# A transformer block on one core: loads moved ahead, turned blocks stored and read in one piece each, TensorE's start and end rearranged

### What is the reference?

```python
def _layernorm(x, axis=-1, eps=1e-05):
    m = jnp.mean(x, axis=axis, keepdims=True)
    v = jnp.var(x, axis=axis, keepdims=True)
    return (x - m) / jnp.sqrt(v + eps)

def attn(x, Wq, bq, Wk, bk, Wv, bv):
    Q = jnp.einsum('bsd,ed->bse', x, Wq) + bq
    K = jnp.einsum('bsd,ed->bse', x, Wk) + bk
    V = jnp.einsum('bsd,ed->bse', x, Wv) + bv
    scores = jnp.einsum('bse,bte->bst', Q, K) / x.shape[-1] ** 0.5
    return jnp.einsum('bst,bte->bse', jax.nn.softmax(scores, axis=-1), V)

def ffn(x, w_gate, w_up, w_down):      # int32 weights, (384, 128), (384, 128), (128, 384)
    wg, wu, wd = (w.astype(x.dtype) / 127.0 for w in (w_gate, w_up, w_down))
    gate = jnp.einsum('bsd,hd->bsh', x, wg)
    up = jnp.einsum('bsd,hd->bsh', x, wu)
    return jnp.einsum('bsh,dh->bsd', jax.nn.silu(gate) * up, wd)

x = x + _layernorm(attn(_layernorm(x), ...))          # x: (16, 256, 128)
x = x + _layernorm(ffn(_layernorm(x), ...))
```

### Which lines change?

- The dummy products at TensorE's start are 16 with 64 columns in place of 9 with 128.
- `load_xT(1)` and the gate/up weights are issued ahead of the first `spread_rstd`, and `load_xT(2)` and the down weights ahead of the third.
- TensorE transposes the first tile of sequence 0 as soon as that tile is normalised.
- `turn_blocks` writes the blocks with one DMA in place of four and puts them in order in the read. The feed-forward input then has its 128 features in another order, so the gate/up weights are given in that order and `normalise2` writes macro tiles 0 to 2 in it.
- In the last residual of macro tile `NM - 2`, the variance add for the next macro tile comes ahead of tile 2 instead of tile 3.
- At the end of the first branch TensorE waits for the last mean squares.

```diff
--- before.py
+++ after.py
@@ -207,6 +207,7 @@
 
         xn2_ready = sem("xn2_ready")
         xn2_turned_ready = sem("xn2_turned_ready")
+        first_tile_ready = sem("first_tile_ready")
         blocks_ready = sem("blocks_ready")
         blocks_stored = sem("blocks_stored")
         xn2T_landed = [sem("xn2T_landed0"), sem("xn2T_landed1")]
@@ -345,27 +346,25 @@
             for n in range(1, len(X_LOADS)):
                 load_x(n)
             load_xT(0)
+            load_xT(1)
+            sp.dma_start(wguT_int[:], wguT_in).then_inc(wgu_loaded, 16)
             spread_rstd(0)
             spread_rstd(1)
-            load_xT(1)
-            sp.dma_start(wguT_int[:], wguT_in).then_inc(wgu_loaded, 16)
-            spread_rstd(2)
             load_xT(2)
             sp.dma_start(wdT_int[:], wdT_in).then_inc(wd_loaded, 16)
-            for g in range(3, len(FAR_GROUPS)):
+            for g in range(2, len(FAR_GROUPS)):
                 spread_rstd(g)
 
             def turn_blocks(m, u):
 
                 sp.wait_ge(blocks_ready, m - TURNED + 1)
-                row = xn2_rows[m - TURNED]
-                for b in range(P // Q):
-                    sp.dma_start(row.rearrange("(c q) (b e) -> b q c e", q=Q, b=P // Q)[b],
-                                 xn2_blocks[b * Q:(b + 1) * Q, u].rearrange("q c k e -> q c (k e)")).then_inc(blocks_stored, 16)
-                sp.wait_ge(blocks_stored, (m - TURNED + 1) * 64)
+                rows = xn2_rows[m - TURNED]
+                sp.dma_start(rows, xn2_blocks[:, u].rearrange("p c k e -> p (c k e)")).then_inc(blocks_stored, 16)
+                sp.wait_ge(blocks_stored, (m - TURNED + 1) * 16)
                 if m >= TURNED + 2:
                     sp.wait_ge(xn2T_ready, m - 1)
-                sp.dma_start(xn2T_all[:, u], row).then_inc(xn2T_landed[u], 16)
+                sp.dma_start(xn2T_all[:, u].rearrange("d (b f) -> d b f", b=P // Q),
+                             rows.rearrange("(b q) (c f) -> (q c) b f", b=P // Q, c=D // Q)).then_inc(xn2T_landed[u], 16)
 
             def store(m, u):
                 if added_tiles(m):
@@ -791,6 +790,8 @@
                 for j in tiles_of_step:
                     last = nc.vector.tensor_scalar(xn[:, u, j], x_sb[:, bass.ds(b * J + j, 1), :], mv1[:, u, j, 0:1],
                                                    rstd_all[:, u, LN1, j:j + 1], ALU.subtract, ALU.mult)
+                    if isinstance(b, int) and b == 0 and j == 0:
+                        last.then_inc(first_tile_ready, 1)
                 if J - 1 in tiles_of_step:
                     last.then_inc(xn_ready, 1)
 
@@ -886,9 +887,14 @@
                 elif m >= 3:
                     dve.wait_ge(xn2T_ps, m - 2)
                 for k in range(FK):
-                    t = bass.ds(m * FK + k, 1)
-                    last = nc.vector.tensor_scalar(xn2[:, m % 3, k:k + 1], x1_sb[:, t, :], neg_mean[:, t], rstd2[:, t],
-                                                   ALU.add, ALU.mult)
+                    t = m * FK + k
+                    to = xn2[:, m % 3, k]
+                    if m < TURNED:
+                        to = to.rearrange("p (q c) -> p c q", q=Q)
+                    else:
+                        to = to.rearrange("p (c q) -> p c q", q=Q)
+                    last = nc.vector.tensor_scalar(to, x1_sb[:, t].rearrange("p (c q) -> p c q", q=Q), neg_mean[:, t:t + 1],
+                                                   rstd2[:, t:t + 1], ALU.add, ALU.mult)
                 last.then_inc(xn2_ready if m < TURNED else xn2_turned_ready, 1)
 
             def transpose_blocks(m, u):
@@ -897,7 +903,7 @@
                     return
                 dve.wait_ge(xn2_turned_ready, m - TURNED + 1)
                 if m >= TURNED + 2:
-                    dve.wait_ge(blocks_stored, (m - 1 - TURNED) * 64)
+                    dve.wait_ge(blocks_stored, (m - 1 - TURNED) * 16)
                 nc.vector.transpose(xn2_blocks[:, u].rearrange("p c k e -> p k c e"),
                                     xn2[:, m % 3].rearrange("p k (c e) -> p k c e", e=Q)).then_inc(blocks_ready, 1)
 
@@ -943,7 +949,7 @@
                     for k in half:
                         if k in added_tiles(m):
                             continue
-                        if m == NM - 2 and k == FK - 1:
+                        if m == NM - 2 and k == FK - 2:
                             last_variances(NM - 1, 1 - u, (0,))
                         last = nc.vector.scalar_tensor_tensor(
                             y_out[:, m % 3, k:k + 1], y_tile(m, u, k).unsqueeze(1), rs_y[:, u, k:k + 1],
@@ -1044,13 +1050,14 @@
 
         @block.tensor
         def _(pe):
-            WARM_UP = 9
+            WARM_UP = 16
+            WARM_COLS = 64
 
 
             def projection_weights():
                 pe.wait_ge(warm_ready, 1)
                 for _ in range(WARM_UP):
-                    nc.tensor.matmul(bank_p[:, 0:P], warm_tile[:], warm_tile[:], start=True, stop=True)
+                    nc.tensor.matmul(bank_p[:, 0:WARM_COLS], warm_tile[:], warm_tile[:, 0:WARM_COLS], start=True, stop=True)
                 pe.wait_ge(const_ready, 10)
                 wq, wk, wv = (w_cen[:, n, 0:D] for n in range(3))
                 pe.wait_ge(bias_scaled, 2)
@@ -1079,10 +1086,14 @@
 
                 if not runs(b, NB) or is_far(b):
                     return
-                pe.wait_ge(xn_ready, b + 1)
                 if b >= 1:
+                    pe.wait_ge(xn_ready, b + 1)
                     pe.wait_ge(xnT_ready, b)
+                else:
+                    pe.wait_ge(first_tile_ready, 1)
                 for j in range(J):
+                    if b == 0 and j == 1:
+                        pe.wait_ge(xn_ready, 1)
                     last = nc.tensor.transpose(bank_t[:, j * P:(j + 1) * P], xn[:, u, j], ident[:])
                 last.then_inc(xnT_ps, 1)
 
@@ -1238,6 +1249,8 @@
             with pe.If(lo_used == 0):
                 seam_b(exact_hi=True)
                 run_phase_b(pe, partial(step_b, exact_hi=True))
+
+                pe.wait_ge(ms_y_ready, parts_before(NM - 1) + len(halves(NM - 1)))
             with pe.Else():
                 seam_b(exact_hi=False)
                 run_phase_b(pe, partial(step_b, exact_hi=False))
@@ -1260,7 +1273,8 @@
     given["L0_attn_Wqkv"] = np.stack([np.asarray(inputs["L0_attn_" + w]) for w in ("Wq", "Wk", "Wv")], 1)
     given["L0_attn_bqkv"] = np.stack([np.asarray(inputs["L0_attn_" + b]) for b in ("bq", "bk", "bv")], 1)
     w_down = np.asarray(inputs["L0_ffn_w_down"])
-    given["L0_ffn_w_gate_upT"] = np.stack([np.asarray(inputs["L0_ffn_w_gate"]).T, np.asarray(inputs["L0_ffn_w_up"]).T], 1)
+    gate_up = np.stack([np.asarray(inputs["L0_ffn_w_gate"]).T, np.asarray(inputs["L0_ffn_w_up"]).T], 1)
+    given["L0_ffn_w_gate_upT"] = gate_up.reshape(-1, 32, *gate_up.shape[1:]).swapaxes(0, 1).reshape(gate_up.shape)
     given["L0_ffn_w_downT"] = w_down.T.reshape(-1, 128, w_down.shape[0]).transpose(1, 0, 2)
     for name in given:
         a = np.ascontiguousarray(given[name])
```

### Where does the old version spend its time?

How to read it: one execution, slowest core, us unless ns; L and a number is a source line. 1 busy time by engine, 2 the same in 40 slices (tenths; PEclk the granted TensorE clock), 3 DMA queues, 4 the chain that set the end, 5 groups by cost and what they waited for, 6 DMA issues and landing times.

```text
span 113.7 us, 2467 instructions
## 1 busy us (share of the span) xinstructions
PE 104.5 (92%) x691; PEld 93.2 (82%) x691; DVE 89.4 (79%) x287; ACT 84.5 (74%) x320; POOL 57.3 (50%) x125
## 2 busy tenths in 40 slices
PE   6979999996999999999999999999999999999900
PEld 6868799995788999999997768898989898989900
DVE  0798995738789899899989989989999964737360
ACT  5533787994889999898989999867676757586510
POOL 4373656360887869554336118852433323342860
PEclk9999999999999999999999999999999999999999
DMA  2897005487582320320000033033536342502241
GB/s 87 269 337 253 3 0 41 21 136 274 49 297 22 81 80 13 49 46 3 6 0 0 0 92 92 6 81 108 157 103 190 106 138 66 169 3 90 98 137 53
DMA packets 10846, 10.67 MB, mean 94 GB/s; under 512 B 1872, under 2 KB 9040, under 8 KB 10832
## 3 DMA queue, kind: packets, MB, share of 16 engines
q1 hardware_dynamic: 10544, 10.24, 34.1%
q10 hardware_dynamic: 288, 0.26, 0.7%
HBM read 7.08 MB, written 3.42 MB: 92 GB/s over the span
## 4 chain that ended last, share of the span: by engine, by line
PE 33%; DMA 23%; DVE 17%; ACT 7%; POOL 7%; issue 6%; SPq 4%; POOLq 0%; DVEq 0%; ACTq 0%
DMA rstd_rows<-rstd_far 7%; DMA rstd_bc<-rstd_rows 7%; PE bank_o L1140 6%; DVE xn L890 6%; DMA xn_rows<-xn_blocks 4%; SPq L363 4%; PE bank_k L1116 4%; PE bank_q L1097 3%; PE bank_v L1103 3%; PE bank_p L1129 3%; DVE xn_blocks L901 3%; DMA xn2T_all<-xn_rows 2%; PE bank_p L1195 2%; DMA x_sb<-in_L_attn_x 2%; POOL rs_y L483 2%
## 5 line engine op out<-in xcount | busy, mean ns | idle before, releaser
L465 POOL TENSOR_TENSOR rstd_all<-var_all,minus_half 128x4 f32<-128x4 f32 (+1 forms) x23 | 21.8, 949 | 6.8 <-ACT square_o L537 2.9
L1140 PE MATMUL bank_o<-cv,pT 128*128 128x129 f32 x128 | 17.9, 282 | 0.5 <-ACT pT L575 0.4
L1140 PEld LDWEIGHTS bank_o<-cv,pT 128*128 128x128 f32 x128 | 15.5, 191 | 1.5 <-ACT pT L575 1.5
L548 ACT ACTIVATE square_x<-x_sb,neg_mean 128x128 f32<-128x128 f32 x32 | 12.5, 401 | 0.0
L1195 PEld LDWEIGHTS bank_o<-wdT,hid 128*128 128x128 f32 x96 | 11.8, 191 | 0.6
L486 POOL TENSOR_TENSOR y_out<-y_out,x_sb 128x256 f32<-128x256 f32 x6 | 4.4, 729 | 15.5 <-ACT y_out L618 15.5
L1195 PE MATMUL bank_o<-wdT,hid 128*128 128x128 f32 x96 | 11.8, 275 | 0.0
L575 ACT ACTIVATE pT<-bank_p 128x512 f32<-128x512 f32 x16 | 9.6, 598 | 2.4 <-PE bank_p L1129 2.4
L1097 PE MATMUL bank_q<-xnT,wqk_bias 128*128 128x256 f32 x32 | 9.9, 390 | 1.2 <-DVE xnT L809 0.9
L1195 PEld LDWEIGHTS bank_p<-wdT,hid 128*128 128x128 f32 x84 | 10.4, 192 | 0.5
L919 DVE SCALAR_TENSOR_TENSOR hid<-silu_g,bank_k 128x512 f32<-128x512 f32 x12 | 8.2, 685 | 3.1 <-ACT silu_g L627 3.0
(11 more groups left out here) (131 smaller groups left out, 273.2 us busy)
## 6 DMA issues: line engine op xcount, KB each, us to landing
x_sb<-in_L_attn_x SPq DMA_DIRECT2D x3, 512.0 KB, 6.2
out_x<-y_out SPq DMA_DIRECT2D x6, 256.0 KB, 2.6
rstd_bc<-rstd_rows SPq DMA_DIRECT2D x5, 256.0 KB, 4.2
xn_rows<-xn_blocks SPq DMA_DIRECT2D x20, 64.0 KB, 1.8
xn2T_all<-xn_rows SPq DMA_DIRECT2D x5, 256.0 KB, 2.7
xT_sb<-in_L_attn_xT SPq DMA_DIRECT2D x2, 512.0 KB, 5.5
xT_sb<-in_L_attn_xT SPq DMA_DIRECT2D x1, 384.0 KB, 7.5
wguT_int<-in_L_ffn_w_gate_upT SPq DMA_DIRECT2D x1, 384.0 KB, 6.3
```

The source lines that it names most:

```text
L465: nc.gpsimd.tensor_tensor(rstd, var, minus_half[:, 0:var.shape[1]], ALU.pow).then_inc(rstd_ready, 1)
L548: last = nc.scalar.activation(square_x[:, u, j:j + 1], x1_sb[:, t, :], ACT.Square, bias=neg_mean[:, t], accum_out=ssq_x[:, u, j:j + 1])
L1140: last = nc.tensor.matmul(bank_o[u][:, j * (D + 1):(j + 1) * (D + 1)], pT[:, u, t, j * P:(j + 1) * P], cv[:, u, t, 1:D + 2], start=(t == 0 ...
```

### How long did it take before?

| what | value |
| --- | --- |
| time, median of 3 runs | 116.55 us (116.3 to 116.83) |
| profiled execution: its own time, its span | 115.46 us, 113.7 us |
| TensorE busy (matmul) | 104.5 us, 92% of the span |
| VectorE, ScalarE, GpSimd busy | 89.4, 84.5, 57.3 us |
| TensorE busy in 0 to 11 us | 7.91 us |
| TensorE busy in 11 to 25, 25 to 30, 30 to 40, 40 to 57, 57 to 70, 70 to 107 us | 14.00, 3.98, 9.58, 17.00, 12.75, 37.00 us |
| TensorE's waits of 25 to 35 us | 0.91 us for xnT (sequence 6), 0.23 us for pT (at 31.59 us) |
| dummy products at the start | 18 passes in 3.81 us, from 1.05 us |
| second rstd broadcast | issued at 21.18 us; VectorE, waiting for it, went on at 26.09 us |
| DMA share of 16 engines in 8 to 11, 11 to 15, 15 to 20, 20 to 30 us | 0.84, 0.01, 0.36, 0.57 |
| issue of the first rstd store; its landing | 14.34 us; 2.52 us later |
| granted TensorE clock | 1.00 to 107 us, 0.99 after |

### Did it help?

New time over old: 1.0168, so slower.

| | before | after |
| --- | --- | --- |
| time, median of six runs each | 116.59 us (116.3 to 116.83) | 118.73 us (117.64 to 119.29) |
| ratio, 95% interval | | 1.0168 [1.0118, 1.0218] |
| profiled execution: its own time, its span | 115.46 us, 113.7 us | 118.82 us, 117.0 us |

What follows compares the result with a forecast made beforehand. TensorE was taken to bound the kernel from about 11 to 107 us, with idle time mainly between 25 and 35 us. Terms of -1.1 - 0.2 - 0.25 + 0.1, about -1.4 us, gave 115.2 us, in 114.3 to 116.3.

Steps and rivals of the forecast that it cites:

- the term for the new dummy products: TensorE's start: 32 passes half as wide take 3.4 to 3.9 us, 18 wide ones took 3.81; no change in time.
- the loads moved ahead: Middle: 896 KB moved into 11 to 15 us, where the DMA engines are nearly idle; together 1.1 us less.
- the second broadcast landing 1 us sooner: Middle: the rstd broadcast issued at 21.18 us, with 704 KB behind it instead of 896 KB, comes 1 us earlier.
- sequence 6's wait of 0.91 us: Middle: sequence 6's projection waits for scaled xnT, which waits for the second rstd broadcast; the 0.91 us wait goes.
- a later wait of 0.23 us: Middle: TensorE's 0.23 us wait goes, as GpSimd's gate/up cast stops holding up its pow.
- The earlier variance add: End: the last step's variance add comes one residual product earlier and heads the three pow; 0.25 us saved.
- Holding TensorE in its branch: End: TensorE's wait for the last mean squares before leaving the first branch changes nothing in the time.
- transposing the first tile sooner: Start: TensorE's first transpose no longer waits for both tiles; saves about 0.2 us.
- the turned blocks: The single write shortens a path that TensorE doesn't wait for; no change in time.
- the strided writes: At the seam: strided writes of three normalisations, near the busy VectorE, may cost 0.1 us.
- The rival named in the prediction: First rstd store queues behind the moved 896 KB, takes 5.3 us, broadcasts slip; about 118.3 us; chance of slower 0.09.

### Why was the prediction wrong?

**The main cause.** The step that failed is the term for the new dummy products, which stood in the sum as nothing: the prediction took 32 passes half as wide to last about as long as 18 wide ones. They cost more than all the rest of the change gains. Put into the kernel before alone, they made it 4.6 us slower (121.25 us against 116.68, ratio 1.0404 [1.0316, 1.0492]); with the old ones put back into the changed kernel, it was 4.7 us faster (118.73 to 114.02 us). Two things add up, and the runs tell them apart:

- *A pass of half the columns was not shorter.* The prediction took 32 passes half as wide to last 3.4 to 3.9 us. They lasted 7.09 us, 0.22 us each, where a pass of 128 columns took 0.21 us. So the first real product started 2.9 us later (7.93 against 5.00 us). Why a narrow pass is as long as a wide one stays open. Only the operand that streams was narrowed; the weights stayed 128x128, and the trace has a weight load for each pass. But such a load alone doesn't take 0.22 us: two real products behind the narrow ones, with 128x128 weights and a single column, took 0.29 us together at the same pace (8.47 to 8.76 us), 0.145 us each. The Trainium skill says in "TensorE: Matmul & The Clock Gate", section "LDWEIGHTS (loading the stationary operand)", that the time of a weight load goes by the columns of the weights. By the formula of that page of the Trainium skill 128 columns take about 107 ns, an estimate. No run here varied the columns of the weights.
- *The narrow products left TensorE at half pace.* Behind wide ones the real products soon ran at the full pace (0.54 us from the first `bank_q` pair to the next product, as after a later pause of the kernel). Behind narrow ones it was 1.01 us, although TensorE had been busy almost without a pause from 1.05 us on. The trace's first record of the granted clock, of 1.00, begins where the spacing halves: at 11.5, 12.6 and 13.8 us in the three kernels with narrow dummy products, and at 4.3 to 6.3 us in the five with wide ones. The run with the old nine products, only narrowed, shows this alone: first real product at 5.07 us as before, yet 2.7 us late behind the first score product in its profiled execution, and 118.44 us in all (ratio 1.0136 [1.006, 1.0213]). The control with sixteen products of 128 columns, as many as the change has, lost only 0.63 us at the start (first score product at 9.30 us) and was slower by 0.9% [0.4%, 1.4%]. The Trainium skill says of TensorE's clock, in "TensorE: Matmul & The Clock Gate", section "What's actually happening": "the default state is throttled, and activity releases the throttle." That is in line with the wide products; the narrow ones, as busy by the profile, did not do it while they ran.

TensorE sets the pace from there on. Between the changed kernel and the one that differs from it in the dummy products alone, the delay was 4.31 us behind the first score product (2.75 us of it already at the first real product) and 4.28 us at TensorE's last product.

**The loads: right direction, wrong waits.** The prediction wanted 1.1 us from the loads moved ahead: the second broadcast landing 1 us sooner, sequence 6's wait of 0.91 us gone, and a later wait of 0.23 us, behind GpSimd's weight cast, gone too. In the changed kernel the broadcast still took 4.5 us (before 4.9), the first wait was 0.84 us and the later one 0.23 us as before. Over all profiled executions sequence 6's wait was 0.91 to 1.26 us with the old order of loads and 0.70 to 0.87 us with the new. The 1 us was drawn from one other broadcast of 3.93 us with 704 KB queued behind it. With the same 704 KB behind it, the second broadcast took 4.5 to 4.6 us in the three kernels with the new order, so the bytes behind a broadcast don't set its length alone. What the moved loads did give came mostly later: with them alone TensorE was busy for 15.00 of the 15 us from 35 to 50 us (before 14.88) and for 9.08 us of 25 to 35 us (before 8.68), and the kernel took 115.53 us against 117.07 (ratio 0.9865 [0.9807, 0.9923]). The cast on GpSimd, which had waited 3.4 us for its weights, waited no more; that this is what shortened the later steps fits, but no run changed it alone. So the gain, 1.6 us by the ratio, was of the order of the 1.1 us forecast, while the two waits that the forecast was made of stayed for the most part: that is luck.

**The end: variance right, branch wrong.** The earlier variance add brought the three pow (GpSimd's steps to the factors of the last layer norm) 0.25 us nearer to the start of TensorE's last product (0.77 to 0.52 us), and the last residual as well (2.53 to 2.28 us), as forecast. It wasn't tried alone, but with only TensorE's last wait or only the moved loads added to the kernel before, the pow stayed at 0.78 and 0.77 us. Holding TensorE in its branch was put at nothing. It brought the landing of the last store from 2.9 to 2.2 us after its issue, and alone it took the kernel from 117.07 to 116.18 us (ratio 0.9878 [0.9807, 0.995]).

**The start.** The 0.2 us for transposing the first tile sooner can't be seen after the change, as TensorE came late to that transpose for other reasons. With the old dummy products put back, the first `bank_q` pair started at 7.10 us, against 7.02 us before, so no gain shows there either; there the clock rose about 2 us later than before, which blurs it. It wasn't tried alone. Nor were the turned blocks and the strided writes tried alone; no wait of TensorE for them shows, before or after. The mean normalisation of the feed-forward input, twelve of whose 32 writes are strided, went from 382 to 405 ns.

**The rival named in the prediction** (the first `rstd` store stuck behind the moved loads, 118.3 us) gave nearly the measured time and had nothing to do with it: that store took 3.08 us, against 2.52 before, and not the 5.3 us that the rival needed. That its number came close is luck.

With the old dummy products the rest of the change took 114.02 us (ratio 0.978 [0.9709, 0.9852]), better than the 115.2 us forecast for the whole; TensorE's last wait, which was put at nothing, and the moved loads each gave more than the forecast had for them.

### What carries over to other kernels?

Products that only warm TensorE up have to be judged by two things in the trace: the start of the first real product, and the spacing of the real products behind them. Narrower ones here neither took less time each (0.22 us against 0.21) nor brought the full pace while they ran. A granted clock of 1.00 in a view of the first microseconds is no proof of the full pace: it is also what the view writes where the clock has no record yet. And a start that comes late on the engine that sets the pace is paid in full: where only the dummy products differed, 4.31 us behind the first score product were 4.28 us at the last product.

### What did the runs show of the hardware that was not expected?

- Float32 products with 128x128 weights took 0.22 us a pass with 64 columns and 0.21 us with 128, while TensorE was at the low pace; two with a single column took 0.145 us each.
- 7.1 us of products of 64 columns, back to back, did not raise the pace, and the real products behind them ran at half of it until 11.5 to 13.8 us; behind 18 passes of 128 columns the first `bank_q` pair already ran at the full pace. All the while the granted clock in the profile's rows read 1.00, though the trace has no record of the clock before the moment when the pace doubles.
- How long a small last store takes to land depended on what TensorE's program did: 2.9 to 3.4 us in the five kernels where TensorE left its branch after its last product, 2.1 to 2.4 us in the three where it stayed until the last mean squares.
